# ScalarE writes z into the bank of the down products, and a fifth gate/up product goes ahead of the first turned tile

## The chip, the cores and the metric

The kernel runs on the 8 cores of one Trainium2 chip, each with 128 of the 1024 tokens and no exchange between them. The metric is the device time of the slowest core in microseconds (us). All times here are in us unless another unit stands beside them.

## The reference

One layer of attention and one of experts, each with a residual and a layer norm (`_layernorm(x + f(x))`). The change lies in the second.

```
x = _layernorm(x + attention(x, wq, wk, wv, wo))            # (1, 1024, 256)
logits = x @ router_weight.T + router_bias                  # 16 experts
top_val, top_idx = top_k(logits, 4); softmax over the four
router_scores = zeros at all experts, the four weights at their places
gate_up = x @ gate_up_proj[e] + gate_up_proj_bias[e]        # every expert e, 256 -> 512
gate = min(gate_up[..., ::2], 7);  up = clip(gate_up[..., 1::2], -7, 7)
glu = gate * sigmoid(1.702 * gate)
out = sum over e of router_scores[:, e] * (((up + 1) * glu) @ down_proj[e] + down_proj_bias[e])
return _layernorm(x + out)
```

## The kernel before, in words

Each core holds its 128 tokens on the 128 partitions. The attention ends in `zT`, the normalised rows without their scale, turned; `route` turns them back into the rows `z_rows` and gives the logits. z = `z_rows` times `rstd`, the scale that GpSimd finds. z is both the input of the experts and the residual.

All 16 experts are computed for all tokens. The weights come in f32 and are split into a high part (`up_hi`, rounded to f32r) and a low part (`up_lo`, the rest), so that a gate/up product is three pairs of fast products (`gate_up`, L481): high by high, high by low, low by high. ScalarE rounds the high parts of experts 6 to 15 (`up_high`, L547), GpSimd those of 0 to 5 and all low parts (`up_low`, L951), in order of the experts.

For expert e the engines pass it on as follows:

- TensorE: `gate_up(e)` into one of four banks, `b_gu[e % 4]`. It waits until VectorE has read the bank's last expert (`up1_ready`, e - 3 of them) and until `up_lo` of e is there.
- VectorE: `add_bias` (gate half L835, up half L839), `bound_gate` (L846), `bound_up` (L853, which frees the bank), and, when ScalarE's GLU is there, `hidden(e)` (L823), which multiplies by the score of the expert. For e below 7 hidden(e - 1) stands between the two halves of `add_bias(e)`.
- ScalarE: `glu(e)` (L660) into a bank of one buffer, so it also waits for `hidden(e - 1)`.
- TensorE: `transpose_hidden(e)` (L502), the turn. ScalarE: `copy_hidden(e)` (L667) of the turned tile to `hid_t[e % 2]`. TensorE: `down(e)` (L509), four passes for each of two f32 products, summed over all experts in one bank, `b_acc`.

Every engine works through its own queue in the order in which the code is written; nothing is reordered. The order of TensorE is set by `turned_before(e)`: before `gate_up(e)` stand the turns of the experts e - lag, behind it their downs, and the lag falls from 4 to 2 on the way. Where it falls, two turns and two downs stand together. ScalarE's order is set by `copied_before(e)` and by `HIGH_LEAD`: behind `glu(e)` stands the rounding of expert e + 6. The z of the residual is put into `b_acc` by a product of `ident` with z (`add_input`, L516), the first of that bank's sum; behind it stands the turn of the scores (L529) and then hidden 0. At the end come the turn, copy and down of 14 and 15, and the last layer norm.

The weights are loaded by SyncE's queue without regard to these orders, apart from waits that are long past when the experts start; two late loads of gate/up biases wait for `up_biased` of earlier experts.

Of the kernel before, what the change touches and what calls it, by code (L numbers as in the profile page):

```python
# [8 lines left out]
ACT = mybir.ActivationFunctionType  # L9
# [7 lines left out]
T, C = 1024, 256  # L17
P = 128
# [5 lines left out]
CC = C // P  # L24
# [7 lines left out]
E, D, TOPK = 16, 256, 4  # L32
# [12 lines left out]
DOWN_EARLY = 6  # L45
HIGH_LEAD = 6
DOWN_LAG = 5
# [31 lines left out]
def build(nc, a, bias_kept, out):  # L79
    with ExitStack() as ctx:  # L80
        def sb(name, shape, dt=F32, until=ctx):
            return until.enter_context(nc.sbuf_tensor(name, shape, dt))
# [28 lines left out]
        rstd = sb("rstd", [P, 1])  # L111
        z = sb("z", [P, C])
        zT = sb("zT", [P, CC, P])
# [71 lines left out]
        b_wo = [bank[6][:, 0:C], bank[7][:, 0:C]]  # L185
        b_resid, b_scores, b_glu = bank[5][:, 0:P], bank[1][:, P:2 * P], bank[5][:, 0:D]
        b_proj = [bank[3][:, 0:P], bank[4][:, 0:P]]
# [8 lines left out]
        b_ht = bank[0:2]  # L196
        b_acc = bank[4]
        top_idx = bank[1][:, E:E + 8].bitcast(U32)
# [20 lines left out]
        def turned_before(e):  # L219

            def lag(x):
                return GU if x < 7 else GU - 1 if x < 9 else LAG

            return range(e - lag(e - 1), e - lag(e) + 1)
# [56 lines left out]
        def _(pe):  # L281
# [222 lines left out]

            def down(e):
                pe.wait_ge(s["hid_t_ready"], e + 1)
                pe.wait_ge(dn_in[e], 16)
                for c in range(CC):
                    m = pe.matmul(b_acc[:, 0:C], hid_t[e % 2][:, c, :], w_dn[e][:, c, :], start=False,  # L509
                                  stop=e == E - 1 and c == CC - 1)  # L510
                m.then_inc(s["down_done"], 1)

            def add_input():

                pe.wait_ge(s["z_ready"], 1)
                pe.matmul(b_acc[:, 0:C], ident, z[:, :], start=True, stop=False)  # L516

            def add_down_bias():

                pe.wait_ge(s["down_b_in"], 16)  # L520
                pe.wait_ge(s["scores_t_ready"], 1)
                pe.matmul(b_acc[:, 0:C], scores_t[:, :], down_b[:, :], start=False, stop=False)

            gate_up(0)
            for e in range(1, GU):
                gate_up(e)
            add_input()
            pe.wait_ge(s["scores_ready"], 1)
            pe.transpose(b_scores, scores[:, :], ident).then_inc(s["scores_transposed"], 1)  # L529
            for e in range(GU, E):  # L530
                for d in turned_before(e):
                    transpose_hidden(d)
                gate_up(e)
                for d in turned_before(e):
                    down(d)
# [8 lines left out]
        def _(act):  # L544
# [101 lines left out]
            act.wait_ge(s["logits_ready"], 1)  # L646
            act.activation(z[:, :].rearrange("p (c n) -> p c n", c=CC), z_rows, ACT.Copy, scale=rstd[:, :]).then_inc(s["z_ready"], 1)
            act.wait_ge(s["top_val_ready"], 1)
# [19 lines left out]

            def copied_before(e):

                if e >= GU + 1:
                    return turned_before(e + (2 if e == GU + 1 else 1)) if e != GU + 2 else ()
                return range(e - 2, e - 1) if e >= 3 else ()

# [6 lines left out]
            for e in range(1, E):  # L681
                for d in copied_before(e) if e < E - 1 else (E - 2,):
                    copy_hidden(d)
                glu(e)
                if HIGH_POOL + HIGH_EARLY <= e + HIGH_LEAD < E:
                    up_high(e + HIGH_LEAD)
            copy_hidden(E - 1)
# [326 lines left out]
```

## Time and profile before

| | |
|---|---|
| median of 3 runs, slowest core | 80.14 (79.95 to 81.01) |
| the profiled execution | 79.32 |
| its span, slowest core (7) | 77.5 |
| spans of the 8 cores | 75.5 to 77.5 |
| TensorE busy on core 7 | 68.0, 88% |
| GpSimd, VectorE, ScalarE busy | 53.5, 54.6, 42.9 |

The span is what lies between the first and the last instruction of a core; the profiled execution takes 1.8 more than its span. In the profile's rows PE is TensorE, PEld its weight loads, DVE VectorE, ACT ScalarE, POOL GpSimd, SP SyncE. A row that ends in brackets had idle time in front of it on its engine, as long as the number says, ended by what stands behind the arrow. A TensorE row's length holds the drain of its last product, so that the distance between two starts says how long the engine was taken. Tile names come without their buffer's number.

### The profile page before, as it was taken

What the parts mean: (1) busy time and instruction counts of PE and PEld (TensorE: products, weight loads), DVE (VectorE), ACT (ScalarE), POOL (GpSimd) and SP (SyncE); (2) the same over time, 40 slices, a digit from 0 to 9 for tenths busy, and PEclk for the clock granted to TensorE, in tenths of its full rate; (3) what the DMA queues carried; (4) which work ended last, traced back from release to release, by engine and by line L of the source; (5) the groups of instructions that cost most, each with busy time, mean ns of one, the idle gap of its engine ahead of it and who ended that gap; (6) DMA issues with size and microseconds to landing.
All of it is one profiled execution on the core that took longest, in us unless ns stands there. A gap on an engine that the chain in (4) does not pass through costs nothing.

```text
span 77.5 us, 1350 instructions; the slowest of 8 cores (75.5 to 77.5 us)
## 1 busy us (share of the span) xinstructions
PE 68.0 (88%) x379; PEld 50.8 (66%) x379; DVE 54.6 (70%) x143; ACT 42.9 (55%) x137; POOL 53.5 (69%) x52
## 2 busy tenths in 40 slices
PE   3998874999989999998999999999999999979500
PEld 1367652866547578785888888888888888856300
DVE  5308868699898272499999959988488877892320
ACT  4303668999799355696388788782743033313000
POOL 7990199999999999999929999999994000000030
PEclk9999999999999999998888999999999999999997
DMA  0747989999999999899999979989897100000001
GB/s 0 226 99 213 216 285 279 352 354 288 329 362 294 314 195 216 307 375 232 233 312 355 355 256 340 303 290 357 284 390 273 61 4 0 0 0 0 0 0 68
DMA packets 6470, 17.08 MB, mean 220 GB/s; under 512 B 768, under 2 KB 1296, under 8 KB 6464
## 3 DMA queue, kind: packets, MB, share of 16 engines
q1 hardware_dynamic: 6224, 16.76, 70.3%
q10 hardware_dynamic: 240, 0.25, 1.1%
q8 instruction: 3, 0.05, 0.3%
q14 instruction: 3, 0.02, 0.1%
HBM read 16.84 MB, written 0.16 MB: 219 GB/s over the span
## 4 chain that ended last, share of the span: by engine, by line
PE 47%; POOL 35%; issue 7%; DVE 6%; POOLq 1%; ACT 1%; DVEq 0%
PE bank L481 22%; PE bank L509 19%; POOL up_lo L951 15%; POOL up_hi L944 8%; PE bank L502 5%; POOL bias_split L937 2%; POOL v_slots L920 1%; POOL bias_rows L932 1%; POOL bias_split L935 1%; POOLq L80 1%; DVE gate L807 1%; POOL rstd L959 1%; POOL cen L918 1%; POOL bias_rows L909 1%; DVE bank L835 1%
## 5 line engine op out<-in xcount | busy, mean ns | idle before, releaser
L951 POOL TENSOR_TENSOR up_lo<-w_up,up_hi 128x1024 fp32r<-128x1024 f32 x16 | 37.7, 2380 | 1.8 <-ACT up_hi L547 1.4
L509 PE MATMUL bank<-w_dn,hid_t 128*128 128x256 f32 x64 | 16.7, 389 | 0.5 <-ACT hid_t L667 0.5
L509 PEld LDWEIGHTS bank<-w_dn,hid_t 128*128 128x128 f32 x64 | 12.2, 193 | 3.2 <-ACT hid_t L667 1.2
L667 ACT ACTIVATE hid_t<-bank 128x256 f32<-128x256 f32 x16 | 5.9, 384 | 14.5 <-PE bank L502 14.5
L609 ACT ACTIVATE probs<-bank,neg_max 128x128 f32<-128x128 f32 x32 | 11.2, 391 | 0.3 <-DVE neg_max L746 0.3
L481 PE MATMUL bank<-up_hi,zT_hi 128*128 128x512 f32 x32 | 11.4, 436 | 0.0
L823 DVE SCALAR_TENSOR_TENSOR hid<-up,scores,bank 128x256 f32<-128x256 f32 x16 | 7.7, 479 | 4.5 <-DVE up L853 2.4
L547 ACT ACTIVATE up_hi<-w_up 128x1024 fp32r<-128x1024 f32 x10 | 10.5, 1050 | 0.3 <-DMA w_up<-in_w_up 0.3
L481 PE MATMUL bank<-up_lo,zT_hi 128*128 128x512 f32 x32 | 10.3, 404 | 0.0
L481 PE MATMUL bank<-up_hi,zT_lo 128*128 128x512 f32 x32 | 10.2, 401 | 0.0
L963 POOL TENSOR_TENSOR var_eps<-y_mv,root_consts 128x1 f32<-128x1 f32 x1 | 0.2, 190 | 14.5 <-DVE y_mv L803 14.5
L835 DVE SCALAR_TENSOR_TENSOR bank<-bank,rstd,bias 128x256 f32<-128x256 f32 x16 | 7.8, 488 | 1.2 <-PE bank L481 1.0
L839 DVE SCALAR_TENSOR_TENSOR bank<-bank,rstd,bias 128x256 f32<-128x256 f32 x16 | 7.8, 485 | 0.0
L660 ACT ACTIVATE bank<-gate 128x256 f32<-128x256 f32 x16 | 6.2, 386 | 2.3 <-DVE gate L846 2.3
L609 ACT ACTIVATION_READ_ACCUMULATOR probs<-bank,neg_max 128x1 f32 x32 | 7.4, 231 | 0.0
L481 PEld LDWEIGHTS bank<-up_hi,zT_lo 128*128 128x128 f32 x32 | 6.2, 193 | 1.5
L481 PEld LDWEIGHTS bank<-up_lo,zT_hi 128*128 128x128 f32 x32 | 6.1, 192 | 1.3
L846 DVE TENSOR_SCALAR gate<-bank 128x256 f32<-128x256 f32 x16 | 6.6, 415 | 0.0
L853 DVE TENSOR_SCALAR up<-bank 128x256 f32<-128x256 f32 x16 | 6.6, 414 | 0.0
L502 PE MATMUL bank<-eye,hid 128*128 128x128 f32 x32 | 6.0, 280 | 0.4 <-DVE hid L823 0.4
L746 DVE TENSOR_REDUCE neg_max<-bank 128x4 f32<-128x512 f32 x8 | 5.5, 683 | 1.2 <-PE bank L303 1.2
L944 POOL CAST up_hi<-w_up 128x1024 fp32r<-128x1024 f32 x6 | 6.2, 1039 | 0.1
(127 smaller groups left out, 103.7 us busy)
## 6 DMA issues: line engine op xcount, KB each, us to landing
w_up<-in_w_up SPq DMA_DIRECT2D x16, 512.0 KB, 14.5
w_dn<-in_w_dn SPq DMA_DIRECT2D x16, 256.0 KB, 16.1
bias<-bias_kept SPq DMA_DIRECT2D x6, 512.0 KB, 17.6
w_q<-in_w_q SPq DMA_DIRECT2D x1, 256.0 KB, 3.8
w_o_t<-in_w_o_t SPq DMA_DIRECT2D x1, 256.0 KB, 4.4
xT<-in_x_t SPq DMA_DIRECT2D x1, 192.0 KB, 3.4
kv_tab<-in_kv_tab ACTq DMA_DIRECT2D x1, 152.0 KB, 3.6
late_tab<-in_late_tab SPq DMA_DIRECT2D x1, 152.0 KB, 4.8
```

The costliest lines, as they stand in the source:

```text
L481: m = pe.matmul(b[:, :], zt[:, c, :], w[e][:, c, :], start=i == 0 and c == 0, stop=i == 2 and c == CC - 1)
L502: m = pe.transpose(b_ht[e % 2][:, c * P:(c + 1) * P], hid[e % 2][:, c * P:(c + 1) * P], ident)
L509: m = pe.matmul(b_acc[:, 0:C], hid_t[e % 2][:, c, :], w_dn[e][:, c, :], start=False, stop=e == E - 1 and c == CC - 1)
L547: act.activation(up_hi[e][:, :, :], w_up[e][:, :, :], ACT.Copy).then_inc(s["up_hi_ready"], 1)
L609: m = act.activation(probs[n % P_RING][:, g, :], b_s[n % S_RING][:, g * P:(g + 1) * P], ACT.Exp, bias=neg_max[:, n, g:g + 1], accum_out=de ...
L823: dve.scalar_tensor_tensor(hid[k][:, :], up1[k][:, :], scores[:, e:e + 1], b_glu, ALU.mult, ALU.mult).then_inc(s["hid_ready"], 1)
L835: dve.scalar_tensor_tensor(b[:, 0:D], b[:, 0:D], rstd[:, :], bias[:, e % BIAS_RING, 0:D], ALU.mult, ALU.add).then_inc(s["gate_biased"], 1)
L839: dve.scalar_tensor_tensor(b[:, D:2 * D], b[:, D:2 * D], rstd[:, :], bias[:, e % BIAS_RING, D:2 * D], ALU.mult, ALU.add).then_inc(s["up_bi ...
L846: dve.tensor_scalar(gate[e % 2][:, :], b_gu[e % GU][:, 0:D], LIMIT, None, ALU.min).then_inc(s["gate_ready"], 1)
L853: dve.tensor_scalar(up1[e % 2][:, :], b_gu[e % GU][:, D:2 * D], 1.0 + LIMIT, 1.0 - LIMIT, ALU.min, ALU.max).then_inc(s["up1_ready"], 1)
L944: pool.tensor_copy(up_hi[e][:, :, :], w_up[e][:, :, :]).then_inc(s["up_hi_pool"], 1)
L951: pool.tensor_tensor(up_lo[e][:, :, :], w_up[e][:, :, :], up_hi[e][:, :, :].bitcast(F32), ALU.subtract).then_inc(s["up_split"], 1)
```

## The change

Three things are changed. `b_acc` and ScalarE's GLU bank change places (banks 4 and 5). ScalarE writes z straight into `b_acc` (the instruction that wrote the tile z has another target); the tile z and the product `add_input` go, and the down products and the down bias add to what is in the bank. `down(0)` waits for `z_ready` in its place. `gate_up(4)` goes ahead of the turns of the scores and of hidden 0, and `turned_before` has longer lags: 5 up to expert 7, 4 up to 9, 3 up to 11, then 2. ScalarE's queue is written out in three tables: which roundings stand behind which GLU (`rounded`), which copies before (`copied_before`) and which behind a GLU (`copied_behind`).

```diff
-        z = sb("z", [P, C])
...
-        b_resid, b_scores, b_glu = bank[5][:, 0:P], bank[1][:, P:2 * P], bank[5][:, 0:D]
+        b_resid, b_scores, b_glu = bank[5][:, 0:P], bank[1][:, P:2 * P], bank[4][:, 0:D]
...
-        b_acc = bank[4]
+        b_acc = bank[5]
...
-                return GU if x < 7 else GU - 1 if x < 9 else LAG
+                return GU + 1 if x < 8 else GU if x < 10 else GU - 1 if x < 12 else LAG
...
             def down(e):
+                if e == 0:
+
+                    pe.wait_ge(s["z_ready"], 1)
...
-            def add_input():
-
-                pe.wait_ge(s["z_ready"], 1)
-                pe.matmul(b_acc[:, 0:C], ident, z[:, :], start=True, stop=False)
...
-            gate_up(0)
-            for e in range(1, GU):
+            for e in range(GU + 1):
                 gate_up(e)
-            add_input()
             pe.wait_ge(s["scores_ready"], 1)
             pe.transpose(b_scores, scores[:, :], ident).then_inc(s["scores_transposed"], 1)
-            for e in range(GU, E):
+            for e in range(GU + 1, E):
...
-            act.activation(z[:, :].rearrange("p (c n) -> p c n", c=CC), z_rows, ACT.Copy, scale=rstd[:, :]).then_inc(s["z_ready"], 1)
+            act.activation(b_acc[:, 0:C].rearrange("p (c n) -> p c n", c=CC), z_rows, ACT.Copy, scale=rstd[:, :]).then_inc(s["z_ready"], 1)
...
+            rounded = {2: 8, 3: 9, 4: 10, 5: 11, 7: 12, 8: 13, 10: 14, 11: 15}
...
```

**TensorE, from the end of gate/up 3.** `up_hi3` is the weight of the last piece of gate/up 3, bank1 takes the turned scores, hid0 and hid1 are the two hidden buffers. Before:

```order
L481 MATMUL bank7<-up_hi3,zT_lo 128x512 x2
L516 MATMUL bank4<-z,eye 128x256
L529 MATMUL bank1<-eye,scores 128x128
L502 MATMUL bank0<-eye,hid0 128x128 x2
L481 MATMUL bank2<-up_hi4,zT_hi 128x512 x2
L481 MATMUL bank2<-up_lo4,zT_hi 128x512 x2
L481 MATMUL bank2<-up_hi4,zT_lo 128x512 x2
L509 MATMUL bank4<-w_dn0,hid_t0 128x256 x2
L502 MATMUL bank1<-eye,hid1 128x128 x2
```

After:

```order
L479 MATMUL bank7<-up_hi3,zT_lo 128x512 x2
L479 MATMUL bank2<-up_hi4,zT_hi 128x512 x2
L479 MATMUL bank2<-up_lo4,zT_hi 128x512 x2
L479 MATMUL bank2<-up_hi4,zT_lo 128x512 x2
L523 MATMUL bank1<-eye,scores 128x128
L500 MATMUL bank0<-eye,hid0 128x128 x2
L479 MATMUL bank3<-up_hi5,zT_hi 128x512 x2
L479 MATMUL bank3<-up_lo5,zT_hi 128x512 x2
L479 MATMUL bank3<-up_hi5,zT_lo 128x512 x2
L510 MATMUL bank5<-w_dn0,hid_t0 128x256 x2
L500 MATMUL bank1<-eye,hid1 128x128 x2
```

The product of z is gone and the three pieces of gate/up 4 stand in its place, ahead of the turns of the scores and of hidden 0; down 0 now stands behind gate/up 5.

**ScalarE, from the first copy of a turned tile.** up_hi8 is the rounding of expert 8, the copies of hidden 0, 1 and 2 go to hid_t0, hid_t1 and hid_t0. Before:

```order
L660 ACTIVATE bank5<-gate0 128x256
L547 ACTIVATE up_hi8<-w_up8 128x1024
L667 ACTIVATE hid_t1<-bank1 128x256
L660 ACTIVATE bank5<-gate1 128x256
L547 ACTIVATE up_hi9<-w_up9 128x1024
L667 ACTIVATE hid_t0<-bank0 128x256
L660 ACTIVATE bank5<-gate0 128x256
L547 ACTIVATE up_hi10<-w_up10 128x1024
```

After:

```order
L654 ACTIVATE bank4<-gate0 128x256
L661 ACTIVATE hid_t1<-bank1 128x256
L541 ACTIVATE up_hi8<-w_up8 128x1024
L654 ACTIVATE bank4<-gate1 128x256
L541 ACTIVATE up_hi9<-w_up9 128x1024
L661 ACTIVATE hid_t0<-bank0 128x256
L654 ACTIVATE bank4<-gate0 128x256
L541 ACTIVATE up_hi10<-w_up10 128x1024
```

The copy of hidden 1 stands ahead of the rounding of 8, where it stood behind it.

**ScalarE, around the rounding of expert 15.** The copies into hid_t1 and hid_t0 are those of hidden 9 and 10. Before (the rounding stands behind GLU 9):

```order
L660 ACTIVATE bank5<-gate1 128x256
L547 ACTIVATE up_hi15<-w_up15 128x1024
L667 ACTIVATE hid_t1<-bank1 128x256
L660 ACTIVATE bank5<-gate0 128x256
L667 ACTIVATE hid_t0<-bank0 128x256
L660 ACTIVATE bank5<-gate1 128x256
L667 ACTIVATE hid_t1<-bank1 128x256
```

After (it stands behind GLU 11, the second GLU of the piece):

```order
L654 ACTIVATE bank4<-gate0 128x256
L541 ACTIVATE up_hi14<-w_up14 128x1024
L654 ACTIVATE bank4<-gate1 128x256
L541 ACTIVATE up_hi15<-w_up15 128x1024
L661 ACTIVATE hid_t1<-bank1 128x256
L661 ACTIVATE hid_t0<-bank0 128x256
L654 ACTIVATE bank4<-gate0 128x256
L661 ACTIVATE hid_t1<-bank1 128x256
L661 ACTIVATE hid_t0<-bank0 128x256
```

The rounding of 15 moved two GLUs back, and the copies of hidden 9 and 10 stand together behind it, ahead of GLU 12.

## Rows read from the trace of the kernel before

**Rows 1.** Part 1 of the page: busy time, share of the span, instructions.

```profile
PE 68.0 (88%) x379; PEld 50.8 (66%) x379; DVE 54.6 (70%) x143; ACT 42.9 (55%) x137; POOL 53.5 (69%) x52
```

**Rows 2.** View of the cores: span and mean granted clock.

```profile
core 5: 76.9 us, clock 0.994
...
core 7: 77.5 us, clock 0.975
```

**Rows 3.** Chain of waits, core 7: start us, us, what.

```profile
35.55 0.48 DVE hid L823
...
36.56 1.58 PE bank L481 x6
...
59.38 1.40 PE bank L481 x6
```

**Rows 4.** Timeline, core 7: start us, us, engine, line, op, tiles, [idle before <-releaser].

```profile
34.22 0.40 DVE L853 TENSOR_SCALAR up<-bank 128x256 f32<-128x256 f32 x1
...
34.88 0.69 PE L516 MATMUL bank<-z,eye 128*128 128x256 f32 x2
...
35.40 0.30 PE L529 MATMUL bank<-eye,scores 128*128 128x128 f32 x1
...
36.07 0.49 PE L502 MATMUL bank<-eye,hid 128*128 128x128 f32 x2 [0.37 <-DVE hid L823]
...
36.66 0.41 DVE L853 TENSOR_SCALAR up<-bank 128x256 f32<-128x256 f32 x1
...
37.03 0.40 ACT L660 ACTIVATE bank<-gate 128x256 f32<-128x256 f32 x1
...
38.66 0.42 DVE L853 TENSOR_SCALAR up<-bank 128x256 f32<-128x256 f32 x1
```

**Rows 5.** Timeline, core 5, the same stretch.

```profile
34.23 0.40 DVE L853 TENSOR_SCALAR up<-bank 128x256 f32<-128x256 f32 x1
34.24 0.59 PE L516 MATMUL bank<-z,eye 128*128 128x256 f32 x2
...
36.08 0.44 PE L502 MATMUL bank<-eye,hid 128*128 128x128 f32 x2 [0.58 <-DVE hid L823]
```

**Rows 6.** Timeline, core 7, TensorE and VectorE when the queues are full.

```profile
50.47 0.60 PE L502 MATMUL bank<-eye,hid 128*128 128x128 f32 x4
...
50.83 0.71 PE L481 MATMUL bank<-up_hi,zT_hi 128*128 128x512 f32 x2
...
52.31 1.89 PE L509 MATMUL bank<-w_dn,hid_t 128*128 128x256 f32 x8
...
60.62 1.03 PE L509 MATMUL bank<-w_dn,hid_t 128*128 128x256 f32 x4
60.82 0.49 DVE L835 SCALAR_TENSOR_TENSOR bank<-bank,rstd,bias 128x256 f32<-128x256 f32 x1 [0.17 <-PE bank L481]
...
61.49 0.38 PE L502 MATMUL bank<-eye,hid 128*128 128x128 f32 x2
...
61.62 0.41 DVE L846 TENSOR_SCALAR gate<-bank 128x256 f32<-128x256 f32 x1
```

**Rows 7.** Timeline, core 7, ScalarE.

```profile
47.12 0.39 ACT L660 ACTIVATE bank<-gate 128x256 f32<-128x256 f32 x1 [0.36 <-DVE gate L846]
47.44 1.04 ACT L547 ACTIVATE up_hi<-w_up 128x1024 fp32r<-128x1024 f32 x1
...
48.41 0.39 ACT L667 ACTIVATE hid_t<-bank 128x256 f32<-128x256 f32 x1
...
55.40 1.06 ACT L547 ACTIVATE up_hi<-w_up 128x1024 fp32r<-128x1024 f32 x1 [0.28 <-DMA w_up<-in_w_up]
```

**Rows 8.** Timeline, core 7, GpSimd.

```profile
40.22 18.79 POOL L951 TENSOR_TENSOR up_lo<-w_up,up_hi 128x1024 fp32r<-128x1024 f32 x8 [1.43 <-ACT up_hi L547]
```

**Rows 9.** Stretches, core 7 twice, then core 5: length, busy (x), granted clock, DMA share, GB/s.

```profile
34.00:36.00 2.00, 1.71 (x8) 0.85 1.07 320
36.00:42.00 6.00, 5.93 (x25) 0.81 1.01 279
...
36.00:42.00 6.00, 5.90 (x28) 1.00 1.01 270
```

More of the change, by code:

```diff
@@ L45 @@
 DOWN_EARLY = 6
-HIGH_LEAD = 6
 DOWN_LAG = 5
@@ L509, in down @@
                     m = pe.matmul(b_acc[:, 0:C], hid_t[e % 2][:, c, :], w_dn[e][:, c, :], start=False,
-                                  stop=e == E - 1 and c == CC - 1)
+                                  stop=e == E - 1 and c == CC - 1, skip_group_check=True)
                 m.then_inc(s["down_done"], 1)
-            def add_input():
-                pe.wait_ge(s["z_ready"], 1)
-                pe.matmul(b_acc[:, 0:C], ident, z[:, :], start=True, stop=False)
             def add_down_bias():
@@ L521, in add_down_bias @@
                 pe.wait_ge(s["scores_t_ready"], 1)
-                pe.matmul(b_acc[:, 0:C], scores_t[:, :], down_b[:, :], start=False, stop=False)
-            gate_up(0)
-            for e in range(1, GU):
+                pe.matmul(b_acc[:, 0:C], scores_t[:, :], down_b[:, :], start=False, stop=False, skip_group_check=True)
+            for e in range(GU + 1):
                 gate_up(e)
-            add_input()
             pe.wait_ge(s["scores_ready"], 1)
             pe.transpose(b_scores, scores[:, :], ident).then_inc(s["scores_transposed"], 1)
-            for e in range(GU, E):
+            for e in range(GU + 1, E):
                 for d in turned_before(e):
@@ L667, in copy_hidden @@
                 act.activation(hid_t[e % 2][:, :, :], b_ht[e % 2][:, 0:C].rearrange("p (c n) -> p c n", c=CC), ACT.Copy).then_inc(s["hid_t_ready"], 1)
[L669 to L673, printed above, removed]
+            rounded = {2: 8, 3: 9, 4: 10, 5: 11, 7: 12, 8: 13, 10: 14, 11: 15}
+            copied_before = {4: (2,), 10: (8,), 12: (9, 10), 13: (11, 12), 14: (13,), 15: (14,)}
+            copied_behind = {2: (1,), 5: (3, 4), 7: (5,), 8: (6, 7)}
             glu(0)
@@ L681, in _ @@
             for e in range(1, E):
-                for d in copied_before(e) if e < E - 1 else (E - 2,):
+                for d in copied_before.get(e, ()):
                     copy_hidden(d)
                 glu(e)
-                if HIGH_POOL + HIGH_EARLY <= e + HIGH_LEAD < E:
-                    up_high(e + HIGH_LEAD)
+                for d in copied_behind.get(e, ()):
+                    copy_hidden(d)
+                if e in rounded:
+                    up_high(rounded[e])
             copy_hidden(E - 1)
```

## The prediction

> **What bounds the kernel now.** I read the page first, then the cores, the chain of waits and the timeline around each idle spell of TensorE. TensorE is busy 88% of the span of the slowest core [rows 1]. From the first gate/up product to the last down product it is the engine with nothing to spare: the chain of waits passes from VectorE's first hidden tile, at 35.55 us, to TensorE, whose gate/up pieces at 36.56 and 59.38 stand in it [rows 3], and leaves TensorE only in the tail. Before that it runs through GpSimd and the softmax on VectorE. So two things can move the end: what TensorE does between gate/up 3 and that first turn, and any wait that opens later.
>
> Which core is slowest matters. Core 7 has the longest span, 77.5 us, core 5 the next, 76.9 [rows 2]. Core 7 was granted 0.81 of full speed from 36 to 42 us, with TensorE busy nearly throughout, and core 5 ran that stretch at 1.00, which is 2.4 GHz [rows 9]. I make the sum for core 7 and check it with core 5. The numbers below are start times on the core's own axis. I walk each queue, with the duration and the distance from start to start that the rows give.
>
> **Part 1: z goes to the bank through ScalarE, and its product goes.** On core 7 the product of z starts at 34.88 and the turn of the scores at 35.40 [rows 4]: 0.52 us of TensorE. The instruction of ScalarE stays where it is with the same size; only its target changes. Copies of this size into a bank and out of one are both about 0.39 (0.39 for the first and the third of [rows 7]), so I cost it at nothing; up to 0.1 either way would fall into the slack ahead of the top-4 sum, off TensorE's path. Taken alone this part gains nothing: the turn of hidden 0 starts at 36.07 because VectorE gave the tile only then, and the page shows TensorE idle 0.37 for it [rows 4]. The 0.52 would turn into idle time.
>
> **Part 2: gate/up 4 ahead of the first turn.** This fills the hole. From 34.88 to 36.07 are 1.19 us, of which the turn of the scores is useful; its row of 0.30 ends with the drain, and I take 0.20 [rows 4]. So 0.99 is lost today. In the new order gate/up 4 wants the bank that `bound_up(0)` frees at 34.22 + 0.40 = 34.62 [rows 4], which is before 34.88. It takes 1.58 at core 7's clock [rows 3] and ends at 36.46; with the scores' turn it is 36.66, and with hidden 0's turn (another 0.22 to 0.26) 36.9. Then comes a new wait. Gate/up 5 reuses the bank of expert 1, free at 36.66 + 0.41 = 37.07 [rows 4], so it starts at 37.12: 0.23 of idle time. Saved so far: 0.99 - 0.23 = 0.76.
>
> What is queued behind: ScalarE's copy of hidden 0 now follows a turn that starts at 36.66 and not at 36.07, so GLU 1, which started at 37.03 [rows 4], comes 0.6 later, and VectorE's hidden 1 and everything after it on VectorE up to 0.6 later. `bound_up(2)`, done at 38.66 + 0.42 = 39.08 [rows 4], is then done by 39.7 at the latest. Gate/up 6 wants it after gate/up 5 (to 38.7), down 0 (0.87 [rows 6] / 0.81 = 1.07) and a turn: 40.0. That leaves 0.3, so I cost it at nothing and let the range hold up to 0.3.
>
> **Part 3: the new lags.** The total of turns, products and downs is the same; there are three pairs now and there were two. A pair of turns is 0.36 (50.47 to 50.83), a lone one 0.13 (61.49 to 61.62) [rows 6], so one pair more costs 0.36 - 2 x 0.13 = 0.10.
>
> **Part 4: the roundings.** This is where I expect the gain to go. On ScalarE the row after GLU 11 is now the rounding of expert 15, and the copies of hidden 9 and 10 stand behind it. TensorE wants copy 9 for down 9, right after gate/up 12. Both paths start when gate/up 11 ends and down 8 begins:
> - TensorE: down 8 0.87 (60.62 to 61.49), the two turns 0.36, gate/up 12 1.48 = 2.71 [rows 6].
> - VectorE and ScalarE: gate 11 is bounded 1.41 after the end of its product (60.62 to 61.62 + 0.41) [rows 6]; handoff 0.05; GLU 0.32 to the next start (47.12 to 47.44), rounding 0.97 to the next start (47.44 to 48.41), the copy 0.39 [rows 7]; handoff 0.05. Sum 3.19.
>
> Down 9 waits 3.19 - 2.71 = 0.48. The bounds: 0.3 if GLU 11 finds its tile sooner, 0.7 if VectorE is still at hidden 10 when gate/up 11 ends. Nothing behind absorbs it: TensorE has no slack from there to the tail, whose own waits move along. Before, the rounding of 15 stood behind GLU 9, at 55.40, where it waited 0.28 for its weights [rows 7]; later, it needs no such wait.
>
> GpSimd: its low parts follow the roundings. Rounding 8 moves behind copy 1, so it ends near 41.5, and the low part of expert 8, which began at 40.22 after 1.43 of waiting [rows 8], begins near 41.6 and ends near 44.0. Gate/up 8 wants it at about 45.4 (gate/up 6 from 40.0, then down 1, turn 2, gate/up 7, down 2 and two turns, by the same durations). Slack 1.4, cost nothing. A second wait near 56 us, for rounding 14, costs nothing either.
>
> **The sum.** -0.76 early, +0.10 for the pair, +0.48 at down 9. The early gain lies inside the slow-clock stretch: TensorE now does 0.76 us more work there, and a gate/up takes 1.58 in it against 1.40 outside [rows 3], so if the stretch stays put 0.76 x 0.18 / 1.40 = 0.10 comes back as slower work. Total -0.08, call it -0.1, with -0.5 (down 9 waits 0.3, the pair and the clock nothing) and +0.4 (down 9 waits 0.7, gate/up 6 waits 0.3) as ends. The profiled execution takes 79.32 us, 77.5 of it the span, and would take 79.2. The median before is 80.14, 0.8 above the profiled one, so the forecast is 80.14 - 0.1 = 80.0.
>
> Core 5 as a check: from 34.24 to 36.08 are 1.84, less about 0.16 for the scores' turn at its clock: 1.68 lost [rows 5]. New: gate/up 4 waits for 34.23 + 0.40 [rows 5] and starts at 34.68 (0.44 lost); it ends at 36.08, the two turns at 36.4, and gate/up 5 waits to 37.12 as on core 7, since VectorE's rows at 34.22 and 34.23 agree (0.7 lost); pair and down 9 0.6. Sum 1.74, a loss of 0.06. Two cores with quite different holes both come out near nothing, since the holes are mostly exchanged.
>
> **Rivals.**
> 1. *The early gain stays.* If GLU 11 and its rounding come at least 0.5 earlier against TensorE than I have it, down 9 doesn't wait, and core 7 gains 0.76 - 0.20 = 0.56: 79.6; with the pair and the clock at nothing 79.4. For it: my handoffs could be too long by 0.1 or so. Against: six terms, each from a row, leave a margin of 0.48. 0.15.
> 2. *The clock.* TensorE now has no rest from 28 us to 57 us. Cores 5 and 7 had the same work in the stretch from 36 to 42 and different clocks, 1.00 and 0.81 [rows 9], so it isn't decided by the kernel alone. If a core with core 5's late start is granted 0.81 for as long as core 7 was (0.15 / 0.19 x 2 = 1.6 us of the stretch from 34 to 36 and the 6 after it, 7.6 in all [rows 9]), it loses up to 7.6 x 0.19 = 1.45 over its 76.9: 78.4, which is 0.9 above core 7's span, or 81.0. If the dip is twice as long, 1.45 more: 82.5, slower by over 2%; that is the point from which it decides. For it: fewer holes. Against: the holes that go are under 2 us long, and core 7's dip began near 34.4, before its hole did. 0.10 for the first, 0.03 for the second. The Trainium skill (TensorE: Matmul & The Clock Gate, Part 1) knows 13/16, 0.81, as a peak-current limit that takes a whole die and is held while dense products last; here core 5 of the same die stayed at 1.00 and core 7 came back while busy, so the trace disagrees. Held from 34 us to the end of the span it would cost, in this kernel's rows, up to 38 x 0.19 = 7, so 87; 0.01.
> 3. *GpSimd becomes the bound.* The slack of 1.4 at gate/up 8 would have to go; each us that rounding 8 slips beyond that is lost. A slip of 3 gives +1.6. 0.03.
> 4. *It doesn't do what it says*, the product of z was free all along: that is part 1 taken alone, and the forecast contains it.
>
> **Numbers.** Forecast (79.6 to 80.5) 0.68, rival 1 0.15, rival 2 0.14, rival 3 0.03. The range 79.3 to 81.0 takes in the forecast's own range, rival 1 and the shorter dip. A measurement here can tell 2%, 1.6 us, from no change: faster than 78.5 would need all idle time of part 2 to go and more, 0.02; slower than 81.7 is the longer dip or a starved GpSimd, 0.05; the rest, 0.93, is no change.
>
> **What the profile after would show.** Right: no product of z; gate/up 4 straight behind gate/up 3; an idle spell of 0.2 to 0.7 ahead of gate/up 5 with VectorE's bound of up 1 as its end; 0.3 to 0.7 ahead of down 9 near 58 to 59 us with ScalarE's copy as its end; GpSimd's wait at the low part of 8 grown from 1.43 to 2.5 or more; TensorE's tail as before. Wrong: down 9 without a wait (then rival 1), a wait at gate/up 6 over 0.3, a wait of gate/up 8 for GpSimd, or a clock of 0.81 on more cores or for longer.

## The result and the profile after

The changed kernel took 80.8 us (median of 20 runs, 79.82 to 82.33), the kernel before 80.2 beside it (20 runs, 79.77 to 86.25). The ratio is 1.0074, 95% interval 1.0048 to 1.01. That is a small loss, 0.4 to 0.8 us, within 2% but not nothing; the forecast was 0.1 the other way. Ratios here are made from undisturbed runs alone, so they are not the quotients of the medians, and on one chip used below (the second group) the clock was disturbed in nearly all runs, so that it has medians only.

The profiled execution took 81.0, its span is 79.1, on core 4. From the page of after, parts 1 and 4 and some groups with idle time ahead of them:

```profile
span 79.1 us, 1345 instructions; the slowest of 8 cores (75.9 to 79.1 us)
...
PE 67.4 (85%) x376; PEld 49.9 (63%) x377; DVE 54.3 (69%) x143; ACT 43.0 (54%) x137; POOL 53.7 (68%) x52
...
PE 34%; DMA 24%; DVE 17%; SPq 10%; issue 5%; ACT 3%; POOLq 1%; POOL 0%; DVEq 0%; ACTq 0%
...
L829 DVE SCALAR_TENSOR_TENSOR bank<-bank,rstd,bias 128x256 f32<-128x256 f32 x16 | 7.8, 489 | 5.4 <-DMA bias<-bias_kept 2.7
...
L500 PE MATMUL bank<-eye,hid 128*128 128x128 f32 x32 | 5.8, 274 | 2.0 <-DVE hid L817 2.0
```

TensorE's share fell from 88% [rows 1] to 85%: its work is nearly as long (67.4 against 68.0), the span is longer. The chain no longer runs along TensorE from the first turn on. It holds one DMA, a transfer, and this is its place in the chain of waits of core 4 (start us, us, what):

```profile
33.27 3.52 SPq L239
36.83 19.36 DMA bias<-bias_kept
56.29 0.49 DVE bank L829
```

The load of the gate/up biases of experts 10 and 11, issued at 36.83, lands 19.4 us later, and VectorE's `add_bias(10)` starts with it. No such wait stands in any row of before that the forecast used.

The early stretch of core 4, by its timeline, answers to [rows 4]:

```profile
31.88 0.45 ACT L641 ACTIVATE bank<-bank,rstd 128x256 f32<-128x256 f32 x1 [0.19 <-DVE bank L861]
...
34.72 0.63 PE L479 MATMUL bank<-up_hi,zT_hi 128*128 128x512 f32 x2
...
36.12 0.27 PE L523 MATMUL bank<-eye,scores 128*128 128x128 f32 x1
36.23 0.38 PE L500 MATMUL bank<-eye,hid 128*128 128x128 f32 x2
...
36.58 0.70 PE L479 MATMUL bank<-up_hi,zT_hi 128*128 128x512 f32 x2
...
39.27 0.70 PE L479 MATMUL bank<-up_hi,zT_hi 128*128 128x512 f32 x2
...
40.75 2.39 POOL L945 TENSOR_TENSOR up_lo<-w_up,up_hi 128x1024 fp32r<-128x1024 f32 x1 [2.52 <-ACT up_hi L541]
```

Gate/up 4 stands at 34.72 straight behind gate/up 3, the two turns follow without a wait, and gate/up 5 and 6 start at 36.58 and 39.27, each about 0.2 later than it could: the hole of [rows 4] is filled. GpSimd waits 2.52 ahead of the low part of 8, and nobody waits for that.

The late stretch of the same core is where it goes wrong:

```profile
49.70 0.49 DVE L829 SCALAR_TENSOR_TENSOR bank<-bank,rstd,bias 128x256 f32<-128x256 f32 x1 [0.46 <-DMA bias<-bias_kept]
...
51.98 1.89 PE L510 MATMUL bank<-w_dn,hid_t 128*128 128x256 f32 x8
...
53.53 0.48 DVE L817 SCALAR_TENSOR_TENSOR hid<-up,scores,bank 128x256 f32<-128x256 f32 x1 [0.18 <-DVE up L847]
...
56.18 0.38 PE L500 MATMUL bank<-eye,hid 128*128 128x128 f32 x2
56.29 0.49 DVE L829 SCALAR_TENSOR_TENSOR bank<-bank,rstd,bias 128x256 f32<-128x256 f32 x1 [2.27 <-DMA bias<-bias_kept]
...
57.53 0.39 ACT L654 ACTIVATE bank<-gate 128x256 f32<-128x256 f32 x1 [3.02 <-DVE gate L840]
...
58.54 0.44 PE L500 MATMUL bank<-eye,hid 128*128 128x128 f32 x2 [1.98 <-DVE hid L817]
58.73 0.71 PE L479 MATMUL bank<-up_hi,zT_hi 128*128 128x512 f32 x2
...
59.96 1.04 ACT L541 ACTIVATE up_hi<-w_up 128x1024 fp32r<-128x1024 f32 x1
...
60.91 0.64 ACT L661 ACTIVATE hid_t<-bank 128x256 f32<-128x256 f32 x2
61.32 1.99 PE L510 MATMUL bank<-w_dn,hid_t 128*128 128x256 f32 x8 [0.94 <-ACT hid_t L661]
```

Read it from the top. The bias of expert 8 comes 0.46 late, at 49.70, and sets VectorE back by as much. Gate/up 10 is done at 51.98, where two downs begin. VectorE is free for its bias at 54.02 (56.29 - 2.27) and gets it at 56.29. GLU 10 and hidden 10 slip with it, and the turn of hidden 10 waits 1.98 on TensorE. GLU 11 and the rounding of 15 (59.96) come late too, then the copies of 9 and 10 (60.91), and down 9 waits 0.94. By distances between starts: gate/up 12 begins 2.55 behind the turn of 9, where a pair of turns takes 0.36 [rows 6], and down 9 begins 2.59 behind gate/up 12, where a product takes 1.48. Lost: 2.2 + 1.1 = 3.3 us. Down 9 begins 5.03 behind the start of `add_bias(10)` (56.29 to 61.32), and on all eight cores this distance is 5.03 to 5.08: whatever delays that one instruction reaches TensorE whole.

The spans of the cores go roughly with it (span and mean granted clock):

```profile
core 0: 78.5 us, clock 0.993
...
core 3: 75.9 us, clock 1.000
core 4: 79.1 us, clock 0.987
...
core 7: 76.6 us, clock 0.984
```

On cores 3 and 7 the bias of expert 10 was there in time. On cores 0, 1, 2, 5 and 6 (77.0 to 78.5) VectorE waited 0.43 to 0.92 for it, on core 4 2.27. All eight wait at down 9, 0.27 (core 3) to 0.96 (core 6); core 7 waits 0.47, since VectorE is still at hidden 10 when gate/up 11 ends. In the profiled execution of before VectorE waits for no bias on any core.

Why does the same load come too late now? The loads' order is not changed. But with the longer lags gate/up 10 stands two downs further forward in TensorE's order, so that VectorE asks for its bias sooner. The cores start at different times, so I count from each core's first gate/up product (28.34 on core 4 of after, 28.46 on core 7 of before). In before `add_bias(10)` started 26.28 to 27.43 behind it, when gate/up 10 was done; in after it could have started at 25.12 to 26.21, 1.3 sooner on average. Experts 12 and 13, the other late pair, are met sooner by as much.

The lead is not all of it on core 4. The bias landed 25.58 to 26.80 behind the first product on the other cores that waited, which the order before would have met nearly in time, and 27.95 behind it on core 4, which is late for either order. There the load was issued 8.49 behind the first product, on the other cores 6.89 to 7.90, and in before 6.17 to 7.87.

### The profile page after: what moved, and what is told of

The parts are those of the page before. It is cut to its first block, busy times and chain, and to the rows that moved or that the text cites. A ratio compares the mean times of both kernels' runs of the same rounds, so it can differ in the third digit from the quotient of the medians.

```text
span 79.1 us, 1345 instructions; the slowest of 8 cores (75.9 to 79.1 us)
## 1 busy us (share of the span) xinstructions
PE 67.4 (85%) x376; PEld 49.9 (63%) x377; DVE 54.3 (69%) x143; ACT 43.0 (54%) x137; POOL 53.7 (68%) x52
## 4 chain that ended last, share of the span: by engine, by line
PE 34%; DMA 24%; DVE 17%; SPq 10%; issue 5%; ACT 3%; POOLq 1%; POOL 0%; DVEq 0%; ACTq 0%
DMA bias<-bias_kept 24%; PE bank L510 9%; SPq L239 7%; PE bank L479 5%; PE bank L394 4%; DVE neg_max L740 3%; DVE probs_t L747 3%; PE bank L342 3%; PE bank L314 2%; PE bank L405 2%; SPq L236 2%; PE bank L500 1%; DVE k_t L723 1%; PE bank L352 1%; PE bank L388 1%
## 5 line engine op out<-in xcount | busy, mean ns | idle before, releaser
L510 PE MATMUL bank<-w_dn,hid_t 128*128 128x256 f32 x64 | 16.2, 383 | 1.5 <-ACT hid_t L661 1.4
L500 PEld LDWEIGHTS bank<-eye,hid 128*128 128x128 f32 x32 | 4.2, 140 | 3.5 <-DVE hid L817 2.2
## 6 DMA issues: line engine op xcount, KB each, us to landing
bias<-bias_kept SPq DMA_DIRECT2D x6, 512.0 KB, 18.2
```

The lines of the kernel that those rows point to most:

```text
L500: m = pe.transpose(b_ht[e % 2][:, c * P:(c + 1) * P], hid[e % 2][:, c * P:(c + 1) * P], ident)
```

## Experiments

Two explanations stood beside each other: the late biases (theory 2 in the expectations) and the order of ScalarE alone, with the copies of 9 and 10 behind the rounding of 15 (theory 1). The clock was a third. The kernels of a group shared a chip and its runs of the kernel before.

**First group (before: 80.01, 23 runs).** `z_only`: the kernel before with only the first part of the change.

```diff
-            add_input()
...
-            act.activation(z[:, :].rearrange("p (c n) -> p c n", c=CC), z_rows, ACT.Copy, scale=rstd[:, :]).then_inc(s["z_ready"], 1)
+            act.activation(b_acc[:, 0:C].rearrange("p (c n) -> p c n", c=CC), z_rows, ACT.Copy, scale=rstd[:, :]).then_inc(s["z_ready"], 1)
```

> The kernel before with one part of the change alone: banks 4 and 5 change places, ScalarE writes z into the bank of the down products, the product of z is gone. All orders stay. Both theories (the one that puts the loss at the wait ahead of down 9 for ScalarE's rounding of 15, and the one that puts it at the biases that come late by DMA) expect no change: ratio to before 0.995 to 1.003, the 0.4 to 0.5 us of the product turned into idle time ahead of the turn of hidden 0. If this part alone were slower by 0.5% or more, the loss would lie in the bank write and both theories would fall.

Measured: 80.12 (12 runs), ratio 1.0013, 0.9972 to 1.0054, as expected. Its timeline on core 1:

```profile
35.72 0.33 PE L525 MATMUL bank<-eye,scores 128*128 128x128 f32 x1 [0.77 <-DVE scores L887]
36.63 0.44 PE L501 MATMUL bank<-eye,hid 128*128 128x128 f32 x2 [0.58 <-DVE hid L819]
```

The time of the product has turned into idle time ahead of the two turns (the turn of hidden 0 waits 0.40 to 0.58 on all cores). The product was covered.

`copies_first`: the changed kernel, with the copies of 9 and 10 ahead of the rounding of 15.

```diff
-            copied_before = {4: (2,), 10: (8,), 12: (9, 10), 13: (11, 12), 14: (13,), 15: (14,)}
-            copied_behind = {2: (1,), 5: (3, 4), 7: (5,), 8: (6, 7)}
+            copied_before = {4: (2,), 10: (8,), 13: (11, 12), 14: (13,), 15: (14,)}
+            copied_behind = {2: (1,), 5: (3, 4), 7: (5,), 8: (6, 7), 11: (9, 10)}
```

> The changed kernel, with ScalarE's copies of hidden 9 and 10 ahead of the rounding of expert 15 instead of behind it. Theory 1 (ScalarE's order is the loss): the wait ahead of down 9 (0.3 to 0.9 us in the changed kernel) goes on all cores, and 0.5 to 0.9 us of the time with it: ratio to before 0.995 to 1.000. Theory 2 (late biases are the loss): the wait ahead of down 9 shrinks or goes too, but on the slowest core a wait for hidden 10 of up to 2 us stays ahead of its turn, so the ratio stays at 1.003 or more.

Measured: 79.6 (6 runs), ratio 0.9878, 0.979 to 0.9967. That is below what either theory gave (0.995 to 1.000 and 1.003 or more). Down 9 waits on no core, though the bias of 10 is late on seven, by 0.54 to 1.11 on six and by 2.14 on core 3; the turn of hidden 10 then waits 0.22 to 1.27 on three. On core 6:

```profile
55.41 0.49 DVE L829 SCALAR_TENSOR_TENSOR bank<-bank,rstd,bias 128x256 f32<-128x256 f32 x1 [1.11 <-DMA bias<-bias_kept]
...
57.67 0.44 PE L500 MATMUL bank<-eye,hid 128*128 128x128 f32 x2 [0.24 <-DVE hid L817]
```

On core 3:

```profile
55.67 0.49 DVE L829 SCALAR_TENSOR_TENSOR bank<-bank,rstd,bias 128x256 f32<-128x256 f32 x1 [2.14 <-PE bank L479]
...
56.27 0.38 PE L500 MATMUL bank<-eye,hid 128*128 128x128 f32 x2
...
57.92 0.44 PE L500 MATMUL bank<-eye,hid 128*128 128x128 f32 x2 [1.27 <-DVE hid L817]
```

This row names TensorE as what ended the wait, but gate/up 10 was done at 52.06 there; the bias load, issued at 37.37, later than on any other core, is what is left. By starts, the turn of 10 came 57.92 - 56.27 - 0.13 = 1.52 later than it could, so 0.6 of the 2.14 was absorbed. A late bias thus reaches down 9 only because the copies stand behind the rounding. The order of ScalarE is part of the cause, and my theory was wrong to leave it out.

`bias_sooner`: the changed kernel with the loads of these pairs one expert sooner in SyncE's queue.

```diff
+BIAS_AT = {8: 2, 10: 3, 12: 4, 13: 5, 15: 6, 17: 7}
...
-                g = e - BIAS_LAG
-                if g >= 0 and g % BIAS_GROUP == 0 and BIAS_MADE + g < E:
-                    load_bias((BIAS_MADE + g) // BIAS_GROUP)
+                if e in BIAS_AT:
+                    load_bias(BIAS_AT[e])
```

The old rule gives 14, 16 and 18 for the last three.

> The changed kernel, with the loads of the biases of experts 10 to 15 issued sooner in SyncE's queue: those of 10 and 11 ahead of the weights of gate/up 14, the later two one place earlier each. Theory 1: the wait ahead of down 9 shrinks to about 0.5 us and stays; ratio to before 1.000 to 1.005. Theory 2: VectorE's waits for biases near 54 and 60 us go, with them the 2 us at the turn of hidden 10 on the worst core; ratio 0.995 to 1.001. The weights of gate/up 14 land 1 to 2 us later, which should cost nothing, since their rounding comes near 56 us.

Measured: 79.35 (12 runs), ratio 0.9919, 0.9879 to 0.9959, below both theories' ranges and nearer to that of the late biases. No wait for the bias of 10, and down 9 waits 0.26 or 0.27 on all eight cores. VectorE still waits 1.1 to 1.6 for the pair 12 and 13 on five cores, and TensorE doesn't feel it.

`both`: the two edits together.

> The two edits together: copies of hidden 9 and 10 ahead of the rounding of 15, and biases issued sooner. Both theories: no wait ahead of down 9 and none for hidden 10, TensorE without a hole from gate/up 6 to the tail; ratio to before 0.988 to 0.995, which is the 0.5 to 0.9 us that the early gate/up was to bring. If it stays at 1.00 or above, a third cause is at work.

Measured: 79.0 (6 runs), ratio 0.9891, 0.983 to 0.9953; no wait of down 9, but, against the expectation, a later down waits 0.25, 0.46 and 1.44 on three cores behind a late bias of 12. The intervals of the three overlap: one cure takes most of it. So far each cure had been compared with the kernel before and never with the changed one on the same chip.

**Second group (before: 80.41, 11 runs).** The changed kernel again, then the loads sooner in the kernel before, then both orders without the six bias loads.

> The changed kernel as it is, on the chip of the runs beside it. Both theories: the wait ahead of down 9 on every core, 0.3 to 0.9 us; ratio to before 1.003 to 1.011. If the ratio is under 1.00 here, what the first comparison showed depends on the chip.

> The kernel before with the same earlier loads of the biases of experts 10 to 15. If late biases hurt the changed order only, because it has gate/up 10 and 12 one expert ahead of where they stood, this is no change: 0.997 to 1.003. If it gains as bias_sooner did against the changed kernel (over 1%), the loads were a bound of both kernels and the change is not to blame for them.

> The kernel before without the six loads of biases: experts 4 to 15 use the biases of experts 0 to 3, which the kernel makes itself, so the result lacks the right biases and 3 MB of transfers and VectorE's waits for them are gone. Both theories: 0.985 to 1.000 of before, as the rounding of 15 no longer waits for its weights.

> The same cut in the changed kernel (biases of experts 0 to 3 for all, no loads of biases). Theory 2 (late biases): against no_bias_before it is 0.1 to 0.4 us faster, since only the wait of about 0.3 us ahead of down 9 is left against an early gain near 0.5. Theory 1 (ScalarE's order alone): it is as much slower than no_bias_before as the changed kernel is than before, 0.4 to 0.8 us.

Measured, in this order: 80.5 (7 runs), 80.61 (8), 80.17 (6), 80.64 (4). The four don't differ by more than such a chip lets one tell. In the two kernels without these loads experts 4 to 15 add the biases of experts 0 to 3. The changed kernel is 0.1 over the kernel before, less than the 1.003 that both theories expected. `no_bias_changed` came 0.47 above `no_bias_before`, where the late biases wanted it 0.1 to 0.4 below and the rival 0.4 to 0.8 above. Taken by itself that speaks for the rival, but its clock was the lower one too (below), so it decides nothing. The biases were in time here even with the changed order (`changed_again` has no wait for one and 0.26 or 0.27 at down 9 on every core), so this group can't tell the theories apart. It shows the clock instead. The stretches of core 0 of `changed_again` (stretch, length, busy time and number of instructions of PE, PEld, DVE, ACT and POOL, granted clock, DMA share, GB/s):

```profile
36.00:40.00 4.00, 4.00 (x19) 3.20 (x18) 3.22 (x9) 1.26 (x5) 2.42 (x2) 0.85 1.01 303
40.00:44.00 4.00, 4.00 (x18) 3.31 (x17) 3.93 (x11) 3.69 (x7) 2.62 (x2) 0.81 1.03 398
44.00:52.00 8.00, 8.00 (x35) 6.73 (x34) 6.95 (x19) 4.80 (x10) 7.38 (x4) 0.81 0.99 295
52.00:60.00 8.00, 8.00 (x43) 6.67 (x41) 6.36 (x16) 4.80 (x10) 6.10 (x3) 1.00 0.76 260
```

With the changed order all eight cores had a mean clock of 0.947 to 0.964. With the order before (`before_bias_sooner`) only die 1 (cores 4 to 7) had 0.962 to 0.966, and die 0 0.980 to 0.998: its core 0 shows 1.00 in each of these stretches. It was so in nearly all executions here: the mean of die 0 was 0.955 to 0.980 in the 11 with the changed order and 0.984 to 0.996 in 24 of the 25 with the order before. The slowest core's time came out about the same, with die 1 low either way. And VectorE came to the bias of 10 at 54.77 to 55.32 in `changed_again`, where `changed_third`, below, came to it at 52.96 to 53.89: a TensorE at 0.81 is later at its biases. The Trainium skill (TensorE: Matmul & The Clock Gate, Part 1) has 13/16 as a peak-current limit of a whole die that is held while dense products last; the trace agrees with the die here, and not with the end of it: the clock is back at 1.00 at 52 us with TensorE busy 8.00 of 8.00.

**Third group (before: 79.38, 35 runs).** `changed_third` is the changed kernel, `before_sooner_2` and `no_bias_changed_2` repeat two of the kernels above. `short_lags` takes part of the lead back, and it also puts the copies of 9 and 10 ahead of the rounding, so it holds both cures:

```diff
-                return GU + 1 if x < 8 else GU if x < 10 else GU - 1 if x < 12 else LAG
+                return GU + 1 if x < 8 else GU if x < 9 else GU - 1 if x < 10 else LAG
...
-            rounded = {2: 8, 3: 9, 4: 10, 5: 11, 7: 12, 8: 13, 10: 14, 11: 15}
-            copied_before = {4: (2,), 10: (8,), 12: (9, 10), 13: (11, 12), 14: (13,), 15: (14,)}
-            copied_behind = {2: (1,), 5: (3, 4), 7: (5,), 8: (6, 7)}
+            rounded = {2: 8, 3: 9, 4: 10, 5: 11, 7: 12, 8: 13, 9: 14, 10: 15}
+            copied_before = {3: (1,), 4: (2,), 6: (4,), 10: (9,), 11: (10,), 12: (11,), 13: (12,), 14: (13,), 15: (14,)}
+            copied_behind = {5: (3,), 7: (5, 6), 8: (7, 8)}
```

> The changed kernel itself once more, as the yardstick of the three kernels beside it, on a chip whose clock should stay near full. Late biases (my theory): about 0.5 to 0.8 us over the kernel before, with a down 9 that waits 0.3 to 0.9 on most cores and a VectorE that waits 0.4 or more for a pair of biases on most cores between 54 and 60 us. Copies order alone (rival): the same time, but with waits for biases that change nothing: down 9 would wait the same on cores where the biases of experts 10 and 11 are in time. Clock (rival): the time goes over the kernel before only where the granted clock of the changed order is the lower one.

> The kernel before with its bias loads issued sooner, by the same table that brought the changed kernel to 0.992 of the kernel before. Late biases (my theory): the kernel before meets its biases in time, so it gains nothing, within 0.3 us of it. Rival, that the table of loads is simply a better one whatever the order of TensorE (because it moves the loads relative to the weights' in the queue): 0.6 to 1.0 us faster, 79.2.

> The changed kernel without the bias loads of experts 4 to 15: these experts add the biases of experts 0 to 3 that are there already, so the output is another one; every instruction of the engines stays. Late biases (my theory): no wait for a bias can be left, down 9 waits 0.27 on every core (the copies stand behind the rounding of 15 as before), and the time is 0.5 to 1.0 us under the kernel before, 79.2. Copies order alone: down 9 keeps 0.5 to 0.9 on most cores and the time stays at the changed kernel's, over the kernel before. Clock: as the changed kernel, too.

> The changed kernel with gate/up's lead over the down products cut back one expert sooner: the down products of 3 and 4 come earlier, so that gate/up 10, 11 and 12 stand one pair of turns and downs later in TensorE's order; the roundings and copies are placed to match, with copies 9 and 10 ahead of the rounding that stood before them. The bias loads are as in the changed kernel. Late biases (my theory): VectorE reaches the biases of experts 10 to 13 about 1.5 to 2 us later, as in the kernel before, so their waits go or shrink under 0.5, down 9 waits under 0.3, and the time is 0.5 to 1.0 us under the kernel before. Rival, that the lead is what the early gate/up product pays with: with the lead given back the time falls back to the kernel before's, 80.0, and no lower.

Measured: `changed_third` 79.26 (12 runs), ratio 0.9984, 0.9945 to 1.0023: no loss on this chip, where I had expected one of 0.5 to 0.8 us, and late biases of 10 on two cores only. `before_sooner_2` 79.66, 0.9968, 0.9917 to 1.0018: the table of loads is worth nothing measurable to the old order, as expected. `no_bias_changed_2` 79.25, 0.9961, 0.9907 to 1.0015, which misses my 0.5 to 1.0 us: without a late bias to remove there is little to gain. `short_lags` 79.11, 0.9917, 0.9862 to 0.9971, faster as expected; its waits for a bias are 0.16 to 0.41 on three cores, and down 9 waits on none. It can't say which of its two changes did it.

The best evidence is within `changed_third`, where two cores of eight had the bias of 10 late. First its core 4, with the bias in time, from the end of gate/up 11:

```profile
55.71 1.02 PE L510 MATMUL bank<-w_dn,hid_t 128*128 128x256 f32 x4
...
56.57 0.60 PE L500 MATMUL bank<-eye,hid 128*128 128x128 f32 x4
...
56.92 0.71 PE L479 MATMUL bank<-up_hi,zT_hi 128*128 128x512 f32 x2
...
57.47 1.04 ACT L541 ACTIVATE up_hi<-w_up 128x1024 fp32r<-128x1024 f32 x1
...
58.42 0.64 ACT L661 ACTIVATE hid_t<-bank 128x256 f32<-128x256 f32 x2
...
58.84 0.92 PE L510 MATMUL bank<-w_dn,hid_t 128*128 128x256 f32 x3 [0.26 <-ACT hid_t L661]
```

Then core 2, with the bias late by 0.83:

```profile
53.93 0.49 DVE L829 SCALAR_TENSOR_TENSOR bank<-bank,rstd,bias 128x256 f32<-128x256 f32 x1 [0.83 <-DMA bias<-bias_kept]
...
55.81 0.81 PE L500 MATMUL bank<-eye,hid 128*128 128x128 f32 x4
...
56.37 0.72 PE L479 MATMUL bank<-up_hi,zT_hi 128*128 128x512 f32 x2
...
58.97 0.70 PE L510 MATMUL bank<-w_dn,hid_t 128*128 128x256 f32 x2 [0.95 <-ACT hid_t L661]
```

From gate/up 12 to down 9 are 1.92 on core 4 and 2.60 on core 2, and the pair of turns takes 0.35 and 0.56. So 0.83 of lateness cost TensorE 0.68 + 0.21 = 0.89: it passes through whole. Down 9 again begins 5.04 behind `add_bias(10)`. On core 0 it was 0.17 late and down 9 waited 0.47; on the six where it was in time, 0.26 or 0.27. The rival, copies alone, wanted the same wait on all, so it falls.

**Fourth group (before: 79.53, 23 runs).** Now the dose. `changed_bias_later` and `before_bias_later` put the loads of experts 8 to 13 one expert later in either order (`sooner_again` is `bias_sooner`, `changed_fourth` the changed kernel):

```diff
+BIAS_AT = {8: 2, 10: 3, 13: 4, 15: 5, 17: 6, 18: 7}
...
```

> The changed kernel as the yardstick of the three kernels beside it. Late biases (my theory): its time against the kernel before goes with the number of cores on which VectorE waits for a bias of experts 10 or 11: with none or two such cores 0.99 to 1.00 of the kernel before, with six or more 1.005 to 1.01. On each core by itself, down 9 waits 0.27 where that bias was in time and up to 1.0 where it was late. Copies order alone: down 9 waits the same on cores with and without a late bias.

> The changed kernel with the bias loads of experts 8 to 13 put one expert's loads later in the queue. Late biases (my theory): what was a chance becomes the rule: VectorE waits 1 us or more for the biases of experts 10 and 11 on nearly all cores, down 9 or the turn of hidden 10 waits 1 or more, and the time is 0.8 to 2 us over the changed kernel beside it. Rival, that these waits lie off the path: the changed kernel's time within 0.3.

> The kernel before with the same bias loads put later by the same amount. Late biases through the lead (my theory): the order before asks for the biases of experts 10 and 12 about 2 us later, so the same delay costs it less than half of what it costs the changed kernel: 0 to 0.6 us over the kernel before. Rival, that a late bias costs any order of TensorE the same: as much as the changed kernel loses beside it, 0.8 to 2 us.

> The changed kernel with its bias loads sooner, beside the changed kernel itself this time. Late biases (my theory): no wait of VectorE for the biases of 10 and 11, down 9 waits 0.27 on all cores, and the time is 0.3 us (where biases were mostly in time anyway) to 1.2 us (where they were late) under the changed kernel. Rival, that the gain seen against the kernel before was the changed order's own on that chip: the same time as the changed kernel within 0.2.

| | median | ratio to before |
|---|---|---|
| changed_fourth | 79.64 | 1.0016 (0.9976 to 1.0057) |
| changed_bias_later | 82.57 | 1.0297 (1.0233 to 1.0361) |
| before_bias_later | 80.41 | 1.0103 (1.0043 to 1.0164) |
| sooner_again | 79.39 | 0.9957 (0.9907 to 1.0006) |

By the ratios the same delay costs the changed order 2.2 us (1.0297 against 1.0016) and the order before 0.8 (1.0103). Both are a little more than expected, up to 2 and up to 0.6. The median 82.57 is higher still because of the clock, as the profiled execution shows. In the changed order, core 1:

```profile
56.33 0.49 DVE L829 SCALAR_TENSOR_TENSOR bank<-bank,rstd,bias 128x256 f32<-128x256 f32 x1 [2.29 <-DMA bias<-bias_kept]
...
58.58 0.44 PE L500 MATMUL bank<-eye,hid 128*128 128x128 f32 x2 [1.71 <-DVE hid L817]
...
61.37 1.99 PE L510 MATMUL bank<-w_dn,hid_t 128*128 128x256 f32 x8 [0.95 <-ACT hid_t L661]
```

In the order before, core 0:

```profile
56.07 0.49 DVE L835 SCALAR_TENSOR_TENSOR bank<-bank,rstd,bias 128x256 f32<-128x256 f32 x1 [2.01 <-DMA bias<-bias_kept]
...
56.51 1.02 PE L509 MATMUL bank<-w_dn,hid_t 128*128 128x256 f32 x4
...
58.32 0.44 PE L502 MATMUL bank<-eye,hid 128*128 128x128 f32 x2 [0.79 <-DVE hid L823]
```

There the turn starts 1.81 behind a down that takes 0.87 [rows 6], so 2.01 of lateness cost 0.94 and 1.07 were absorbed; down 9 waits on no core. On core 1 a lateness of 0.78 cost nothing. The old order has about 1.1 us of cover for its biases, the new one none at down 9.

The slowest cores of the profiled execution of `changed_bias_later`, 3 and 7 (81.4 and 81.5, mean clock 0.950), lost time in another way. Core 7, stretches as above:

```profile
58.00:62.00 4.00, 3.02 (x10) 2.06 (x11) 3.63 (x11) 2.87 (x6) 3.36 (x2) 0.71 0.10 33
62.00:66.00 4.00, 4.00 (x12) 3.15 (x11) 0.47 (x1) 0.39 (x1) 1.31 (x1) 0.50 0.01 2
```

The turn of hidden 10 had waited 2.02 there and 1.86 on core 3, and in the gate/up product behind it the clock fell to 0.50, 1.2 GHz. The next two downs then took 3.78 on core 3, where they took 1.99 on core 1. Other cores had spells of 1.90 (core 6) and 1.98 (core 4 of after) and stayed at 1.00, so the length of the spell alone doesn't decide it. A core had a mean clock of 0.95 in three of the seven executions of this kernel, and each of the three took over 83 us. No core of the result's 20 was below 0.96.

`changed_fourth` had one core with a late bias of 10 (0.57, down 9 0.87) and came out just above the 0.99 to 1.00 expected for so few. `sooner_again` had none; it is 0.25 us under it, less than the 0.3 to 1.2 expected, and the difference is too small for these intervals.

What stays open is why the loads land later on one chip, or in one run, than in another. The bias loads' median from issue to landing is 18.2 in the page of after and 17.2 in that of `changed_third`; that of experts 10 and 11 was issued at 35.20 to 36.83 in after and at 34.55 to 36.25 in `changed_third`. Only the order of the loads was varied here. The changed kernel was never traced beside the kernel before on the chip of the result; the cause of its loss is shown by its own trace and by the dose on another chip.

## Why the prediction was wrong

- **Part 1 (z's product free alone)** was right: `z_only` is at 1.0013, and the write of z takes 0.45 into the bank on all eight cores of after, where it took 0.47 or 0.48 into the tile in before.
- **Part 2 (the hole)** was right. Ahead of gate/up 5 it had 0.23 lost on core 7 and 0.7 on core 5. From the turn of hidden 0 to gate/up 5 are 0.35 on core 4 (36.23 to 36.58) and 0.87 on core 0, where a turn takes 0.13 [rows 6]: 0.2 and 0.7. Gate/up 4 itself waits 0.55 on core 0 and 0.21 on core 2, as the check with core 5 had it (0.44). Gate/up 6, costed at nothing with up to 0.3 in the range, loses 0.2 on core 4 (38.92, its turn, to 39.27).
- **Part 3 (one pair of turns more)**: a pair still takes 0.35.
- **Part 4 (down 9 waits 0.48)** is the step that failed. Where the bias is in time the working holds: from the end of gate/up 11 to down 9 it had 3.19 against 2.71, and core 4 of `changed_third` shows 3.13 (55.71 to 58.84) against 2.69, a loss of 0.44. But the working let VectorE's path start when gate/up 11 ends, which took for granted that VectorE had its operands for experts 10 and 11, and its bounds, "0.3 if GLU 11 finds its tile sooner, 0.7 if VectorE is still at hidden 10 when gate/up 11 ends", left out the one operand that VectorE fetches from memory. With the lead that the change gives gate/up 10, this path starts at the landing of the bias. On core 4 the step took 1.1 at down 9 and 2.2 more at the turn of 10: 3.3 where 0.48 stood, and part of that is a load that was late there for either order. The rounding of 15 in front of the copies, which the prediction did see, is what lets the lateness through to down 9.
- **GpSimd** (costed at nothing) was right: 2.52 at the low part of 8 (forecast 2.5 or more), 3.65 near 59 on the late core, without effect.
- **The sum**, -0.1, is what two chips gave where few biases were late: -0.12 (79.26 against 79.38) and +0.11 (79.64 against 79.53), neither clear of noise. The match is in part luck, as these figures still hold a late bias on two cores and on one: with the loads sooner the order gained 0.3 (`sooner_again`, 0.9957) to 0.6 (`bias_sooner`, 0.9919). On the chip of the result it was +0.6, with the bias of 10 late on six cores of the profiled execution. The early gain did not fail; the lead that makes it is also what asks for the biases sooner.
- **Rivals.** None named the loads. The clock (rival 2) wasn't it in the profiled execution, whose lowest mean is 0.982, but the second group shows that it exists: all cores low, core 0 at 0.81 until 52 us, at the same time as the order before within that chip's noise. GpSimd never bound, and the early gain did not stay (rival 1): down 9 waited everywhere.

The error could have been seen. [rows 7] had a rounding that waited 0.28 for its weights at 55.40, a sign that the loads run close behind their use there. I read it as a wait that the new order would be rid of, instead of asking which other load is met earlier.

## What to carry to other kernels

When a reordering makes one engine run ahead, list every operand of each step that moves forward, the loaded ones too, and compare their landing with the new time of use; a load that shows no wait in one execution may have no cover left in the next. Put the issue of the late loads forward by as much as the products. A copy that TensorE waits for should not stand behind a rounding of 1.04 us that is wanted later. And compare two traces by the distance from an event that both have, since the cores start at different times.

## What the runs showed of the hardware

A load of 512 KB took 18.2 us from issue to landing (median of the biases' six on core 4 of after); most of it was behind other loads, I suppose, and no run shows it; the landing moved by 2 us and more between cores of one execution (waits for the same bias from nothing to 2.27). The write of z by ScalarE was a little shorter into the bank than into the tile (0.45 on eight cores, 0.47 or 0.48 on eight). On one chip the granted clock of 0.81 took one die with the old order and both with the new one, at about the same time of the slowest core. And on another chip the clock of two cores fell to 0.50 after TensorE had been idle for about 2 us, while it stayed at 1.00 on cores with as long a spell.

The fastest versions measured are the changed kernel with copies 9 and 10 ahead of the rounding and the loads sooner (`both`, 0.9891), with the copies alone (0.9878) and with the shorter lags (0.9917). All three beat the kernel before, and their intervals don't tell them apart. They were measured on two chips.
